# A decoder layer on one core: q and k reordered to (dimension, head), 4 KB rows for the score operands, and a new plan of slots

## The chip, the core and the metric

The kernel runs on one core of a Trainium2 chip. The core has five engines that run side by side and meet at semaphores: PE (TensorE, the matrix products), DVE (VectorE), ACT (ScalarE), POOL (GpSimd) and SP (SyncE, which here only issues transfers). Sixteen DMA engines move data between the chip's memory and the on-chip buffer of 128 partitions (rows). Products land in a second small memory of banks, from which DVE and ACT read. The metric is device time in microseconds (us), lower is better. The kernel before took 328.43 us (median of 3 runs, 327.45 to 328.92).

## The reference, cut to what matters

Two sequences of 256 tokens with 512 features go through one decoder layer:

```
normed = layernorm(x) * g + b
q, k, v = bitlinear(normed, Wq), bitlinear(normed, Wk), bitlinear(normed, Wv)   # rows rounded to 8 bits, weights to -1, 0, 1
q, k = rope(q), rope(k)            # x*cos + concat(-x2, x1)*sin, the halves of 16 dimensions swapped
scores = q k^T / 4; attn = softmax(scores); out = attn v                        # 32 query heads, 8 key heads, 16 dims
x = layernorm(x + bitlinear(out, Wo))
x = layernorm(x + fake_quant(x) @ fake_quant(ctx))                              # ctx: 512 x 512 for each sequence
x = layernorm(x + (silu(x @ Wg) * (x @ Wu)) @ Wd)                               # 4-bit weights, 1376 inner features
```

The change touches how q and k are made and laid out for `scores`, and the order in which the pieces of the whole are issued.

## The kernel before, in words

**The plan.** `make_plan` (L87) writes out one list of steps. Each engine's program walks through this same list in order and issues its own part of every step; so the order of the list is the order of work on every engine, and nothing overtakes anything on one engine.

**The start.** SP issues all loads from one queue: x of the first sequence, the layer norm weights, an identity (`ident`), the attention weights (`w_raw`), x of the second sequence, Wo, then the rope tables (`trig`, L458), small tables, ctx. ACT sums the absolute weights (L790), scales them in place (L798); DVE normalises and rounds the tokens, rounds the weights to ternary into `w_q` (L1093, L1094) and makes `w_swap`, a copy whose 8-column halves of each head are exchanged (L1097), for the rotated part of rope.

**The q/k steps.** Ten steps `qk (b, c)`, five for each sequence b. A step makes 128 of the 640 columns of q and k (c = 4 holds the 8 key heads and comes first). PE makes two products of 128 x 256, by `w_q` and by `w_swap` (L548). DVE multiplies by the rope tables (L1142) and adds the halves (L1161), ACT writes an fp16 high part (L809), DVE the fp16 rest (L1149). For the key step one more copy of each is written in the other order (L808, L1152). SP writes the step to a scratch tensor in memory (L472). After the fifth step of a sequence it waits for all five writes and issues eight loads (L479, L480) that gather `qk_stack`: 4 groups of 16 rows (q high or low against k high or low), 40 heads, 256 tokens. A partition is one of the 16 dimensions, and each head's 256 tokens (512 bytes) come from another place. Rows 64 and 65 take the row maxima later; rows 64 to 127 are cleared by POOL (L989), and the score products already run over all 128 rows.

**The row maxima.** 64 steps `max (s, q, pair)`: s is a set of 8 heads (4 sets for each sequence), q a half of the tokens. PE makes two score products (L594), DVE reduces them (L1208); two banks take turns. After four of them `max_end` splits the 8 maxima in an fp16 high (L1215) and low part (L1216). After both halves `maxT` turns them (PE L602, ACT L871) and SP sends two transfers of 4 KB to rows 64 and 65 of `qk_stack` (L495). The first score product `st` of the set waits for these (L634).

**The slots.** 32 slots z follow. A slot has one step `st` (PE L638, exponent on ACT L877), two of the remaining maxima, in every second slot `pv` (L652), every fourth `norm`. Ahead of the slots MAX_LEAD * 2 = 16 maxima stand in the list. Beside this the slots carry 35 units of weight unpacking: 24 `gu` units in the first GU_SLOTS slots, 11 `down` units after slot 16 + DOWN_FIRST (PE L624 to L627, ACT L857, L769, L784, DVE L1229, L1053, POOL L950). Ten `post` steps of the first sequence (projection, two layer norms, ctx product, from `attn_max` to `x2_T`) are spread from slot 18 to slot 16 + POST_END, and the first 8 `ffn` steps of the first sequence from slot 16 + FFN_FIRST to the last. `spread` (L82) gives the slot of each.

**The tail.** After the slots come the ten post steps of the second sequence; FILL says how many steps of the list `fill` (three `ffn`, `h_end`, three `down_mm` and `down_out` for each of two token tiles of the first sequence) follow each. Then the 11 `ffn` steps and the down products of the second sequence.

**Other order.** The weight scales are split by ACT and POOL (`split`, `ints`, `split_end`; POOL L996, L1006, L1010); SPLIT_END_AT and CTX_REST_AT say after how many of the leading maxima steps the last of these and of the ctx steps stand.

## Time and profile before

| | us |
|---|---|
| median of 3 runs | 328.43 (327.45 to 328.92) |
| the profiled execution | 329.48 |
| its span, first to last instruction | 327.7 |
| busy: PE / DVE / ACT / POOL | 218.4 / 206.6 / 172.1 / 107.0 |
| mean granted PE clock | 0.892 of full speed |

The profile is of one execution. The span leaves 1.78 us of its time outside. Busy times are sums over the span and hide stages: DVE is nearly full in the first half, PE in the last third. The granted clock was at 0.5 from about 56 to 89 us. Read it by stages: up to 36 us the start, to 60 us the q/k steps, to about 85 us the leading maxima, to 237 us the slots, to 278 us the tail's mixed part, then the second sequence's ffn and down products.

### The profile page before, as it was taken

How to read it: one execution, taken by the hardware profiler on the slowest of the kernel's cores; microseconds unless marked ns; L12 is line 12 of the kernel's file. 1: busy time of each engine (PE TensorE's matmuls, PEld its weight loads, DVE VectorE, ACT ScalarE, POOL GpSimd, SP SyncE). 2: the span in 40 equal slices, each digit the busy share in tenths (PEclk: the TensorE clock that was granted, in tenths of full speed). 3: DMA queues.
4: the chain of work that ended last, by engine and by line, in shares of the span. 5: the costliest groups of instructions: out<-in, count | busy, mean ns of one | idle time of the engine just before them, and what ended most of it. 6: DMA issues, size and time to landing. Idle time of an engine off the chain costs nothing.

```text
span 327.7 us, 4185 instructions
## 1 busy us (share of the span) xinstructions
PE 218.4 (67%) x1366; PEld 122.8 (37%) x1366; DVE 206.6 (63%) x476; ACT 172.1 (53%) x286; POOL 107.0 (33%) x114
## 2 busy tenths in 40 slices
PE   0013564046766675676693846999888859999992
PEld 0013453011222222222232224666566314888740
DVE  1899779479498888888867764544336572533233
ACT  1589645842389794976527353877643502233200
POOL 1159899180044442433011121244421220222200
PEclk9999999555599999999876676999979989999998
DMA  7950658999100000000000000000000000000001
GB/s 211 404 223 0 227 197 86 97 145 88 9 3 2 0 1 3 0 3 1 3 0 1 0 0 4 0 3 0 2 0 2 0 1 32 34 2 0 2 25 40
DMA packets 10933, 15.16 MB, mean 46 GB/s; under 512 B 1440, under 2 KB 8512, under 8 KB 10400
## 3 DMA queue, kind: packets, MB, share of 16 engines
q1 hardware_dynamic: 10912, 14.89, 21.0%
q8 instruction: 11, 0.18, 0.2%
q14 instruction: 10, 0.08, 0.1%
HBM read 12.20 MB, written 2.62 MB: 45 GB/s over the span
## 4 chain that ended last, share of the span: by engine, by line
PE 45%; DVE 29%; DMA 8%; issue 7%; ACT 6%; POOL 2%; SPq 2%; DVEq 0%; ACTq 0%; POOLq 0%
PE dve_bank L716 18%; PE dve_bank L739 4%; DMA qk_stack<-qk_scratch 4%; DVE mrow L1208 4%; DVE region_a L1229 4%; PE pv_bank L739 3%; PE pv_bank L652 3%; DVE mhalf L1215 3%; PE dve_bank L594 3%; DVE stats L1028 2%; DMA qk_stack<-maxT 2%; PE st_bank L624 2%; DMA ident<-cst 2%; DVE nibbles L1053 2%; PE dve_bank L548 2%
## 5 line engine op out<-in xcount | busy, mean ns | idle before, releaser
L716 PE MATMUL dve_bank<-tern,w_gu 128*128 128x256 f16 (+1 forms) x528 | 62.0, 279 | 0.4 <-DVEq L1311 0.4
L1208 DVE TENSOR_REDUCE mrow<-dve_bank 128x2 f32<-128x512 f32 x64 | 43.0, 688 | 22.5 <-PE dve_bank L594 20.5
L716 PEld LDWEIGHTS dve_bank<-tern,w_gu 128*128 128x128 f16 (+1 forms) x528 | 53.3, 103 | 10.3 <-DVEq L1311 1.4
L950 POOL TENSOR_TENSOR w_gu<-region_a,w_gu 128x512 f16<-128x512 f32 (+1 forms) x24 | 26.6, 1108 | 59.6 <-ACT w_gu L784 59.6
L594 PE MATMUL dve_bank<-qk_stack 128*128 128x256 f16 x128 | 29.0, 327 | 23.1 <-DMA qk_stack<-qk_scratch 8.8
L877 ACT ACTIVATE probs<-st_bank 128x1024 f32<-128x1024 f32 x32 | 32.6, 1019 | 20.6 <-PE st_bank L638 20.6
L962 POOL TENSOR_TENSOR rstd<-mv,small 128x1 f32<-128x1 f32 x16 | 9.3, 579 | 80.8 <-DVE mv L1031 80.3
L1229 DVE TENSOR_TENSOR region_a<-nib,st_bank 128x512 f32<-128x512 bf16 (+2 forms) x35 | 22.5, 643 | 12.3 <-ACT nib L857 11.1
L1307 DVE SCALAR_TENSOR_TENSOR trig<-trig,dve_bank 128x256 f32<-128x256 f32 (+1 forms) x22 | 9.3, 421 | 31.6 <-ACT trig L922 31.4
L522 PE MATMUL act_bank<-ident,tmp 128*128 128x128 bf16 x48 | 5.9, 261 | 34.8 <-DVE tmp L1122 24.8
L857 ACT ACTIVATE nib<-st_bank 128x512 bf16<-128x512 f32 (+2 forms) x35 | 19.8, 565 | 13.2 <-PE st_bank L627 12.9
L594 PEld LDWEIGHTS dve_bank<-qk_stack 128*128 128x128 f16 x128 | 10.7, 106 | 42.4 <-DVE mrow L1208 18.3
L942 POOL TENSOR_TENSOR region_a<-trig,region_a 128x256 f16<-128x256 f32 (+1 forms) x22 | 15.0, 682 | 27.0 <-ACT region_a L775 26.4
L769 ACT ACTIVATE nib<-nibbles 128x512 bf16<-128x512 int32 (+2 forms) x35 | 20.9, 596 | 4.4 <-DVE nibbles L1053 4.4
L950 POOL TENSOR_TENSOR qk_stack<-region_a,qk_stack 128x512 f16<-128x512 f32 (+1 forms) x10 | 12.0, 1198 | 33.6 <-ACT qk_stack L784 33.6
L638 PE MATMUL st_bank<-qk_stack 128*128 128x512 f16 x64 | 20.7, 407 | 2.7 <-DMA qk_stack<-maxT 2.1
L922 ACT ACTIVATE trig<-dve_bank,small 128x256 f32<-128x256 f32 (+1 forms) x22 | 10.4, 474 | 21.3 <-PE dve_bank L716 21.2
L624 PE MATMUL st_bank<-z_rows,onehot 128*128 128x512 bf16 (+2 forms) x35 | 13.9, 398 | 11.2 <-DVE region_a L1229 11.2
L652 PE MATMUL pv_bank<-probs,v_rows 128*32 128x512 f32 x128 | 17.0, 604 | 1.2 <-ACT probs L877 1.2
L984 POOL TENSOR_SCALAR w_gu<-probs,gixf 128x128 bf16<-128x128 f32 x19 | 17.0, 893 | 1.8
L522 PEld LDWEIGHTS act_bank<-ident,tmp 128*128 128x128 bf16 x48 | 3.5, 112 | 37.5 <-issue 19.6
L775 ACT ACTIVATE region_a<-trig 128x256 f16<-128x256 f32 (+1 forms) x22 | 9.1, 414 | 14.6 <-DVEq L1310 14.6
(172 smaller groups left out, 425.6 us busy)
## 6 DMA issues: line engine op xcount, KB each, us to landing
w_gu<-ctx SPq DMA_DIRECT2D x2, 1024.0 KB, 11.2
qk_stack<-qk_scratch SPq DMA_DIRECT2D x8, 256.0 KB, 9.0
region_a<-wT SPq DMA_DIRECT2D x1, 1536.0 KB, 8.7
state<-x SPq DMA_DIRECT2D x2, 512.0 KB, 6.4
region_a<-woT SPq DMA_DIRECT2D x1, 1024.0 KB, 11.6
out<-state SPq DMA_DIRECT2D x4, 256.0 KB, 2.0
packed_down<-qd SPq DMA_DIRECT2D x1, 768.0 KB, 7.6
w_gu<-qg SPq DMA_DIRECT2D x1, 688.0 KB, 5.0
```

The lines of the kernel that those rows point to most:

```text
L594: last = pe.matmul(dve_bank[k][:, e * S:(e + 1) * S], qk_stack[:, b, h, q * P:(q + 1) * P], qk_stack[:, b, HEADS + h // REP, :], start=Tru ...
L624: pe.matmul(st_bank[0:kk, 2 * a, 0:nn], onehot[:, col, 0:kk], zeros, start=True, stop=False)
L638: last = pe.matmul(st_bank[:, 2 * a + e, :], qk_stack[:, b, HEADS + h // REP, kc * P:(kc + 1) * P], qk_stack[:, b, h:h + 2, :], start=True ...
L652: last = pe.matmul(pv_bank[32 * pair:32 * pair + 32, :], v_rows[:, TPB * b + kc, g0 + pair // 2, :], probs[:, n % 2, pair * 2 * S:(pair + ...
L716: last = pe.matmul(dve_bank[k][0:w, m * S:(m + 1) * S], lhs, rhs[:, c, tokens], start=(c == 0 and n == 0), stop=(c == DC - 1 and n == 2))
L739: last = pe.matmul(bank[:, :], lhs[0:w, j, tokens], rhs, start=(j == 0 and n == 0), stop=(j == FC - 1 and n == 2))
L769: act.activation(nib16[0:kk, n % 2, 0:nn], nibbles[0:kk, n % 2, 0:nn], ACT.Copy).then_inc(nib_ready, 1)
L857: act.activation(nib16[0:kk, n % 2, 0:nn], st_bank[0:kk, 2 * a, 0:nn], ACT.Copy).then_inc(centred_ready, 1)
L877: act.activation(probs[:, n % 2, part * 4 * S:(part + 1) * 4 * S], st_bank[:, 2 * a:2 * a + 2, :].rearrange("p a n -> p (a n)"), ACT.Exp). ...
L950: pool.tensor_tensor(low, w_f32[0:kk, n % 2, 0:nn], high, ALU.subtract).then_inc(low_w, 1)
L1208: dve.tensor_reduce(mrow[:, q, 0, 2 * pair:2 * pair + 2], dve_bank[k][:, :].rearrange("p (e k) -> p e k", e=2), AX.X, ALU.max).then_inc(ba ...
L1229: dve.tensor_tensor(dst, nib16[0:kk, n % 2, 0:nn], st_bank[0:kk, 2 * a + 1, 0:nn], ALU.mult).then_inc(pair_free[a], 1)
```

## The change

- The columns of q and k in a block of 128 are ordered (dimension, head of 8), not (head, dimension). ACT reorders while scaling into `w_turn` (six instructions where there were three). DVE rounds into `w_qk`, blocks 192 wide, whose last 64 columns repeat the first 64; so the exchanged halves of rope are the same 128-wide window moved by 64, and one copy of 1280 elements replaces two.
- The rope tables are loaded by eight transfers of 16 rows (32 KB each) on ACT's own queue ahead of its other work, not by one of 256 KB on SP's.
- The key step is written once; L808 and L1152 go. The scratch tensor has planes [2, 128, 256], and with the new order the 8 heads of one dimension are 4 KB in one piece.
- The gathering is in three parts with semaphores of their own: after the second step of a sequence the keys (4 loads of 64 KB) and the first set of 8 query heads (4 loads of 64 KB), after the fifth the other three sets (4 loads of 192 KB). PE waits at set 0 and at set 1 for its own part.
- In `max_end` the high part is made by `tensor_tensor(max)` of the row with itself in place of `tensor_copy`.
- The plan: MAX_LEAD 8 to 10, SPLIT_END_AT 4 to 11, CTX_REST_AT 12 to 6, GU_SLOTS 16 to 17, POST_END 8 to 10, DOWN_FIRST 4 to 2, FFN_FIRST 8 to 10, and FILL.

```diff
-MAX_LEAD = 8
-SPLIT_END_AT = 4
-CTX_REST_AT = 12
-GU_SLOTS = 16
+MAX_LEAD = 10
+SPLIT_END_AT = 11
+CTX_REST_AT = 6
+GU_SLOTS = 17
-POST_END = 8
-DOWN_FIRST = 4
-FFN_FIRST = 8
+POST_END = 10
+DOWN_FIRST = 2
+FFN_FIRST = 10
-FILL = (1, 1, 0, 2, 1, 1, 1, 1, 1, 2)
+FILL = (2, 1, 1, 3, 0, 1, 0, 1, 1, 3)
...
-            sp.dma_start(trig[:, :, :], cst[:, P:P + 2 * S]).then_inc(in_trig, 16)
...
-                    n = 2 if c == QKC - 1 else 1
-                    sp.dma_start(scratch[b, c:c + n].rearrange("c p a t -> p c (a t)"),
-                                 qk_halves[b][:, c:c + n, :, :].rearrange("p c a t -> p c (a t)")).then_inc(scratch_ready, 16)
-                    if halves % QKC == 0:
-                        sp.wait_ge(scratch_ready, 16 * halves)
-                        for r, a, kc in ((0, 0, QKC - 1), (1, 0, QKC), (2, 1, QKC), (3, 1, QKC - 1)):
-                            dst = qk_stack[DH * r:DH * (r + 1), b, :, :]
-                            src = scratch[b, :, :, a, :].rearrange("c (j d) t -> d (c j) t", d=DH)
-                            sp.dma_start(dst[:, 0:HEADS, :], src[:, 0:HEADS, :]).then_inc(stack_ready[b], 16)
-                            sp.dma_start(dst[:, HEADS:, :], src[:, kc * KV:(kc + 1) * KV, :]).then_inc(stack_ready[b], 16)
+                    part = 0 if c == QKC - 1 else 1 if c == 0 else 2
+                    sp.dma_start(scratch[b, c].rearrange("a p t -> p a t"), qk_halves[b][:, c, :, :]).then_inc(scratch_ready[b][part], 16)
+                    rows = [(r, qk_stack[DH * r:DH * (r + 1), b, :, :]) for r in range(4)]
+                    if c == 0:
+                        sp.wait_ge(scratch_ready[b][0], 16)
+                        for r, dst in rows:
+                            sp.dma_start(dst[:, HEADS:, :].rearrange("d j t -> d (j t)"),
+                                         scratch[b, QKC - 1, r % 2].rearrange("(d j) t -> d (j t)", d=DH)).then_inc(stack_ready[b][0], 16)
+                        sp.wait_ge(scratch_ready[b][1], 16)
+                        for r, dst in rows:
+                            sp.dma_start(dst[:, 0:SET, :].rearrange("d j t -> d (j t)"),
+                                         scratch[b, 0, r // 2].rearrange("(d j) t -> d (j t)", d=DH)).then_inc(stack_ready[b][0], 16)
+                    if c == QKC - 2:
+                        sp.wait_ge(scratch_ready[b][2], 16 * (QKC - 2))
+                        for r, dst in rows:
+                            sp.dma_start(dst[:, SET:HEADS, :].rearrange("d (c j) t -> d c (j t)", j=SET),
+                                         scratch[b, 1:QKC - 1, r // 2].rearrange("c (d j) t -> d c (j t)", d=DH)).then_inc(stack_ready[b][1], 16)
...
-                    if i == (SETS * b, 0, 0):
-                        pe.wait_ge(stack_ready[b], 16 * 8)
+                    if q == 0 and pair == 0 and s % SETS < 2:
+                        pe.wait_ge(stack_ready[b][s % SETS], 16 * (8 if s % SETS == 0 else 4))
...
+            for j in range(SET):
+                act.dma_start(trig[j::SET, :, :].rearrange("d a t -> d (a t)"), cst[0:DH, P:P + 2 * S]).then_inc(in_trig, 16)
...
-                    for n, (a, e) in enumerate(((WQ, WK), (WK, WV), (WV, WALL))):
-                        last = act.activation(w_raw[:, :, a:e], w_raw[:, :, a:e], ACT.Copy, scale=wscale[:, n:n + 1])
+                    for kc in range(DC):
+                        act.activation(turned[:, kc, 0:QKC - 1, :, :], raw[:, kc, 0:QKC - 1, :, :], ACT.Copy, scale=wscale[:, 0:1])
+                    act.activation(turned[:, :, QKC - 1, :, :], raw[:, :, QKC - 1, :, :], ACT.Copy, scale=wscale[:, 1:2])
+                    act.activation(w_raw[:, :, WV:WALL], w_raw[:, :, WV:WALL], ACT.Copy, scale=wscale[:, 2:3]).then_inc(w_scaled, 1)
...
-                    if c == QKC - 1:
-                        act.activation(qk_halves[b][:, c + 1, 1, :], tmp[:, n % 2, 1, 0:S], ACT.Copy)
...
-                    link(dve.tensor_copy(dst[:, :, :, 0, :], src[:, :, :, 1, :]), dve.tensor_copy(dst[:, :, :, 1, :], src[:, :, :, 0, :]))
+                    link(dve.tensor_copy(w_qk[:, :, P:QKW], w_qk[:, :, 0:HALF]))
...
-                    link(dve.tensor_copy(mhalf[:, q, 0, :], mrow[:, q, 0, :]))
+                    link(dve.tensor_tensor(mhalf[:, q, 0, :], mrow[:, q, 0, :], mrow[:, q, 0, :], ALU.max))
```

## Rows read from the trace of the kernel before

**Rows 1.** The page's part 4: shares of the chain of waits by engine.

```profile
PE 45%; DVE 29%; DMA 8%; issue 7%; ACT 6%; POOL 2%; SPq 2%; DVEq 0%; ACTq 0%; POOLq 0%
```

**Rows 2.** Busy by stretch: stretch, length, each engine's us, PE clock, DMA share, GB/s.

```profile
10.00:20.00 10.00, 1.50 (x10) 1.20 (x10) 8.97 (x28) 6.67 (x11) 2.02 (x3) 1.00 1.03 401
60.00:70.00 10.00, 2.62 (x10) 0.82 (x10) 3.82 (x12) 9.05 (x8) 5.21 (x4) 0.50 0.97 138
100.00:120.00 20.00, 13.12 (x76) 4.94 (x73) 17.57 (x34) 17.19 (x31) 8.75 (x8) 1.00 0.00 1
```

**Rows 3.** The chain of waits, two of its pieces: start, us, what.

```profile
53.98 12.76 DMA qk_stack<-qk_scratch
78.65 6.62 DMA qk_stack<-maxT
```

**Rows 4.** Instructions in order of time, 60 to 90 us: start, us, engine, line [idle before].

```profile
67.46 2.68 DVE L1208 TENSOR_REDUCE mrow<-dve_bank 128x2 f32<-128x512 f32 x4 [6.08 <-PE dve_bank L594]
...
70.01 2.78 POOL L1010 TENSOR_TENSOR s_rows<-region_a 32x1376 bf16<-32x1376 f32 x1 [0.18 <-ACT region_a L849]
70.18 2.64 DVE L1215 CAST mhalf<-mrow 128x8 f16<-128x8 f32 x1
...
85.31 1.03 PE L638 MATMUL st_bank<-qk_stack 128*128 128x512 f16 x2 [2.09 <-DMA qk_stack<-maxT]
...
88.52 0.69 DVE L1208 TENSOR_REDUCE mrow<-dve_bank 128x2 f32<-128x512 f32 x1 [4.22 <-PE dve_bank L594]
```

**Rows 5.** Busy by stretch, 2 us while the gathering loads run.

```profile
58.00:60.00 2.00, 0.00 (x0) 0.00 (x0) 1.83 (x10) 1.30 (x2) 0.00 (x0) 0.50 1.30 98
```

**Rows 6.** The page's part 6: transfers by size, median us from issue to landing.

```profile
qk_stack<-qk_scratch SPq DMA_DIRECT2D x8, 256.0 KB, 9.0
```

**Rows 7.** Instructions in order of time, 0 to 36 us.

```profile
4.31 0.83 SPq L458 DMA_DIRECT2D trig<-cst  x1
...
7.83 0.23 DVE L1070 CAST ident<-ident 128x128 bf16<-128x128 f32 x1 [6.52 <-DMA ident<-cst]
...
11.43 1.91 ACT L790 ACTIVATE probs<-region_a 128x2048 f32<-128x2048 f32 x1 [9.42 <-DMA region_a<-wT]
...
19.98 3.23 ACT L798 ACTIVATE region_a<-region_a,small 128x2048 f32<-128x2048 f32 x3 [0.50 <-DVE small L1077]
...
28.83 1.76 DVE L1093 TENSOR_SCALAR tern<-region_a 128x3072 bf16<-128x3072 f32 x1
...
31.62 1.03 DVE L1097 COPY tern<-tern 128x1280 bf16<-128x1280 bf16 x2
```

**Rows 8.** Instructions in order of time, 35 to 60 us: the key step's extra part.

```profile
40.26 0.42 DVE L1152 TENSOR_TENSOR w_gu<-tmp,w_gu 128x256 f16<-128x256 f32 x1
```

**Rows 9.** DVE's groups by line: shapes, count, busy us, mean ns, idle before.

```profile
L1215 DVE CAST mhalf<-mrow 128x8 f16<-128x8 f32 x16 | 10.1, 630 | 0.3
...
L1216 DVE TENSOR_TENSOR mhalf<-mrow,mhalf 128x8 f16<-128x8 f32 x16 | 4.4, 273 | 0.5
```

**Rows 10.** One line's answer: instructions, duration ns min/median/max.

```profile
L1215 DVE CAST mhalf<-mrow x16: 165/172/2641, 70.2 to 198.7; 128x8 f16<-128x8 f32 x16
```

**Rows 11.** Instructions in order of time, 100 to 150 us: two around one max_end.

```profile
118.63 1.20 POOL L950 TENSOR_TENSOR w_gu<-region_a,w_gu 128x512 f16<-128x512 f32 x1 [1.27 <-ACT w_gu L784]
...
118.85 1.00 DVE L1216 TENSOR_TENSOR mhalf<-mrow,mhalf 128x8 f16<-128x8 f32 x1
```

**Rows 12.** Busy by stretch: slots 18 to 23, slots 24 to 31, the mixed tail.

```profile
157.80:199.40 41.60, 25.15 (x117) 10.20 (x114) 29.94 (x70) 19.96 (x33) 6.04 (x7) 0.75 0.00 0
199.40:237.90 38.50, 36.91 (x273) 24.31 (x273) 16.15 (x38) 27.31 (x49) 14.19 (x15) 0.96 0.01 2
240.26:278.37 38.11, 31.51 (x179) 18.11 (x178) 21.27 (x53) 11.41 (x23) 6.81 (x10) 0.91 0.02 8
```

**Rows 13.** PE in order of time, 200 to 284 us.

```profile
250.47 2.82 PE L716 MATMUL dve_bank<-tern,w_gu 128*96 128x256 f16 x24
...
267.83 1.46 PE L739 MATMUL pv_bank<-region_a 128*128 128x512 f16 x3 [3.74 <-DVE state L1321]
```

**Rows 14.** The chain of waits, its last long pieces.

```profile
278.53 28.82 PE dve_bank L716 x264
307.36 14.26 PE dve_bank L739 x66
```

More of the change, by code:

```diff
@@ L24 @@
 WALL = (HEADS + 2 * KV) * DH
+HALF = P // 2
+QKW = P + HALF
 SET = 8
@@ L1202, in _ @@
                     unpack(1)
-                    dve.wait_ge(scratch_ready, 16 * QKC * B)
+                    for b in range(B):
+                        for g, count in enumerate((1, 1, QKC - 2)):
+                            dve.wait_ge(scratch_ready[b][g], 16 * count)
                     dve.wait_ge(abank_done, taken["onehots", 2, 2])
```

47 lines of the change are left out of this document (22 added, 25 removed).

## The prediction, made before the changed kernel was run

> **What bounds the kernel now.** I read the chain of waits first, because it says where a saving would reach the end. It is 45% PE, 29% DVE and 8% DMA [rows 1]: two engines take turns as the bound, and transfers hold a part nothing else fills. The table of stretches then shows which engine has which stage. From 10 to 20 us DVE is busy 8.97 of 10, from 100 to 120 us 17.57 of 20, with ACT at 17.19 just behind; from 60 to 70 us DVE does only 3.82 of 10 and PE 2.62 [rows 2]. That hole is the first thing the change aims at. The chain puts two transfers in and behind it: the gathering of `qk_stack`, 12.76 us from the last issue to landing, and the first transfer of maxima, 6.62 us for 8 KB [rows 3]. The order of time shows what DVE loses by them: it sat idle 6.08 us before the first maximum at 67.46, thus from 61.38; and 4.22 us before 88.52, of which PE's first `st` waited 2.09 us for the transfer of maxima [rows 4]. From 278.53 on PE runs without a gap (28.82 + 14.26 us) [rows 14]; nothing in the change makes that part shorter, so all must be won before it, and what is won before it reaches the end whole, since from 90 us on the loads are in and the engines wait only for each other.
>
> **The change part by part.** All terms are against the profiled execution, 329.48 us (span 327.7 and 1.78 around it); it lies 1.05 above the median of 328.43. I apply the sum to the median.
>
> *1. Rope tables on ACT's queue.* Eight issues; SP's issue of the same table took 0.83 us [rows 7], so at most 6.6 us, on an engine that waits until 11.43 for the weights with 9.42 us idle before it [rows 7]: hidden. The bytes are not hidden. The 256 KB stood behind Wo in the queue; now they move beside x, the norm weights and `ident`, and DVE's serial chain of the start hangs on `ident` (it waited 6.52 us and began at 7.83) [rows 7]. 256 KB cost 0.65 us at the 401 GB/s of 10 to 20 us [rows 2], and 1.3 us at half that. Bounds 0 (they slip into gaps) and +1.3; I take +0.9, nearer the rate bounds since the engines are loaded then.
>
> The Trainium skill ("DMA: Bandwidth & Descriptors", section "Queues, rings and completion order") says that a DMA engine alternates between the queues of two issuers packet by packet. By that rule the tables do not wait behind x; all of their time would fall on the start, +0.65 to +1.3. No run shown so far has a second queue.
>
> *2. Scaling and rounding the weights.* ACT: 3.23 us for 3 instructions becomes six: 2048 elements at the same rate plus three more starts. A pass over 2048 elements takes 1.91 [rows 7], which leaves 0.66 for each of the two of 512, some 0.2 of it the start; so I take +0.6; if writing in steps of 32 bytes halves the rate, +3.8. DVE needs the result at 28.83 only, ACT had it at 19.98 + 3.23 = 23.2 [rows 7]: cover of 5.6 us, both ends hidden on that path. DVE: the rounding of 3072 elements is cut in 2560 + 512 (twice, +0.2 for two starts); the copy of 2 x 1280 (1.03 us) becomes one of 1280, half, -0.5. Sum -0.3; bounds -0.7 and +0.7 (the long windows lose the fast rate, or ACT's later casts delay the last tokens).
>
> *3. The q/k steps.* The key step loses one ACT copy and DVE's L1152 (0.42 us [rows 8], a little of it overlapped with its neighbours, say 0.35), twice. DVE and ACT hand each step to the other, so it is on the path: -0.7, bounds -1.0 and 0.
>
> *4. The gathering.* Before, 1.25 MB a sequence in pieces of 512 B at 98 GB/s with all engines loaded [rows 5]; a load of 256 KB took 9.0 us [rows 6]. Now the same bytes in pieces of 4 KB, and in three parts. The first maximum needs only keys and set 0 of sequence 0: ready about 2 us (a step) after the key step's 40.26 + 0.42 [rows 8], loaded with eight issues of at most 0.83 us behind them. At 401 GB/s [rows 2] the 512 KB take 1.3 us, at the old 98 GB/s 5.4 us: landed by 48 to 55, while DVE cannot start before 61.38. The other sets of sequence 0 (768 KB, 2 to 8 us) start near 50 and are wanted 8 maxima after the first, near 67. Sequence 1 is 12 more issues; SP waits for write landings between them, so its queue is late by some 4 us, but no one needs it before slot 6. At both ends of the rate the wait is gone, so the idle 6.08 us goes: -6.1. The other bound is 0, if something else holds the first maximum; what is next late there is DVE itself (`ints` ends at 61.38) and it is already in the number.
>
> *5. The first transfer of maxima.* Its 6.62 us [rows 3] are shared with sequence 1's gathering, which will be over by then. PE's wait of 2.09 us goes: -2.1. The rest of the 4.22 us is PE doing `st` and a first unit at half clock, and stays. Bounds -4.2 and 0.
>
> *6. Stalls against GpSimd.* At 70.18 a cast of 8 elements took 2.64 us, ending with POOL's L1010 (70.01 + 2.78) [rows 4]; its usual time is 0.172 [rows 10]. In all, L1215 took 10.1 us in 16, that is 7.3 over 16 x 0.172 [rows 9, 10]. Two moves. First, the start of the maxima by 6 us moves `max_end` onto POOL's L996 (2.8 us, now under DVE's idle time), and SPLIT_END_AT moves L1010 away from it: one stall for one stall, 0, bounds -2.5 and +2.8. Second, the `tensor_copy` becomes a `tensor_tensor`. The rows bound its worth by -7.3 and 0. The `tensor_tensor` beside it, L1216, was free of it in most places (mean 273 ns [rows 9]), but once it began while POOL's L950 ran it took 1.00 us [rows 11]: it was short because the cast before it had done the waiting. I take 0.
>
> The Trainium skill ("SBUF — State Buffer", section "Who interferes with whom") speaks against this edit: a DVE instruction with two SBUF inputs waits for a GpSimd instruction that reads SBUF, just as a copy in a two-port mode does. L950 and L1010 both read SBUF. By the rule the edit saves 0; by the reading that only the cast is held, 7.3.
>
> *7. Four more maxima in the lead.* 20 before slot 0 where 16 were; 4 x 0.67 and a `max_end` of 0.4 are 3.1 us of DVE [rows 4], taken out of slots 22 and 23. Up to 155 us DVE is the bound, so every slot is 3.1 later relative to the lead's start, and this is paid back only where the maxima were: slots 22 and 23 had DVE at 29.94 of 41.60 [rows 12], so not all comes back. I take +1.2, bounds 0 and +3.1. The gu units over 17 slots are the same work, 0.
>
> *8. Post steps over 8 slots, ffn over 6.* `spread` puts the ten post steps in slots 18 to 25 (were 18 to 23) and eight ffn steps in slots 26 to 31 (were 24 to 31, one each); down units start at slot 18 instead of 20. Slots 18 to 23 took 41.60 us with PE 25.15 and DVE 29.94 busy, at a clock of 0.75: no engine is full, the serial chain of the post steps sets the pace. Slots 24 to 31 took 38.50 with PE 36.91 busy [rows 12]. Taking two slots of plain attention (38.50 / 8 less an ffn step of 2.82 [rows 13], about 2 us each) out of the full stretch and into the gaps saves 3.8 if the gaps hold it; if each added slot costs as the six did (6.9), it is 2 x 6.9 - 3.8 = +10.0. The holes, 41.60 - 29.94 = 11.7 us, are wide against 4 us of work, so I take -2.0.
>
> *9. FILL.* The mixed tail took 38.11 us with PE 31.51 busy: 6.6 us of holes, 3.74 of them where PE waited for DVE's L1321 to free the bank before the second tile's down product [rows 12, 13]. Now all three ffn steps go ahead of the projection, all of the first tile's down product stands behind it, and its `down_out` two steps earlier, in `ln_round`; the wait is over before PE comes there, and L1321's three instructions are out of the last layer norm's way. What is late next is that norm's own chain. -2.5, bounds -6.6 and 0.
>
> Sum: +0.9 - 0.3 - 0.7 - 6.1 - 2.1 + 0 + 1.2 - 2.0 - 2.5 = -11.6. 328.43 - 11.6 = 316.8, given as 317.
>
> **The rivals.**
>
> *A, the plan gives nothing.* Terms 7 to 9 cancel: the layer norm chains are serial through POOL and ACT and swallow the fillers. Then -8.3, 320. For it: clock 0.75 and no full engine in slots 18 to 23 [rows 12]. Against: the 3.74 us hole has one plain cause [rows 13].
>
> *B, the cast alone was held by GpSimd.* The edit frees DVE of most of 7.3 us in stages where it is the bound: some 6 more, 311. Against it stands the 1.00 us of L1216 [rows 11].
>
> *C, the two transfer waits come back as others.* The maxima start on time but meet the split of the scales: POOL's L996 and L1010 both hold a `max_end`, and the first unit waits for the scale rows, which come later by SPLIT_END_AT. Then 2.8 and 2.5 are paid and the 2.1 of term 5 is not won: 317 + 7.4, 324.
>
> *D, slower.* The post chain's pace is set per slot, so stretching it over 8 slots costs the +10.0 of term 8, in slots 24 and 25, where neither maxima nor ffn steps fill PE and its clock stays down. With 3.1 of the lead not returned and nothing from FILL: -8.3 + 3.1 + 10.0 = +4.8, 333. With -8.3 + 3.1 = -5.2 before it and 3.8 saved by it, it decides from the point where an added slot costs over (5.2 + 3.8) / 2 = 4.5 us. Against: the tail shows the same ten steps done in 38.11 us with 31.51 of PE work beside them [rows 12], so the chain does take filling.
>
> That the change doesn't do what it says: the 128-row products with cleared rows are in the kernel before already and give 0.
>
> **How the numbers follow.** Forecast (most of 1 to 9) 0.55; A 0.22; B 0.08; C 0.08; D 0.07. About 0.5%, or 1.6 us, is what a measurement of this kernel tells from no change. Faster: forecast, A, B and most of C, 0.88; same: the upper edge of C and mixtures with D, 0.05; slower: D, 0.07. The range reaches over A and C to 325, and down to 310 for B with the lower bounds of 5 and 9; D and the far ends are left out.
>
> **What would show it.** Right: DVE's first maximum near 61 us with under 1 us idle before it; gathering loads landing in under 5 us; the first `st` near 80 with no wait for `maxT`; the L1215 row's successor still with some instructions of about 1 us; slots 18 to 31 in 78 us or less; PE's long last piece beginning near 267. Wrong: `ident` landing later than 9.5; a first maximum after 64; L1215's mean near 0.17 us (B); slots 24 and 25 at 6 us or more each (D); a hole before the second tile's down product.

## The result and the profile after

| kernel | median, us | range of 4 runs | ratio to before, 95% |
|---|---|---|---|
| before | 328.68 | 327.45 to 329.81 | |
| changed | 320.28 | 319.40 to 325.84 | 0.9736 [0.9681, 0.9792] |

The change saves 8.4 us by the medians, 2.6% by the ratio. The forecast was 317 us, the range 310 to 325. The changed kernel's profiled execution was a slow one (325.84 us, granted clock 0.898), so the ratio leaves it out, the median of the other three being 319.55 us. The rows below are those of the same kernel profiled a second time: 321.81 us, span 320.0, clock 0.913. Against the profiled 329.48 of before that is -7.7.

The page's busy line (part 1) and its shares of the chain of waits (part 4) come first. The chain has lost half of its DMA (8% before [rows 1]), and ACT, 6% before, is at 11%.

```profile
PE 219.2 (68%) x1366; PEld 122.8 (38%) x1366; DVE 209.1 (65%) x475; ACT 173.8 (54%) x287; POOL 105.8 (33%) x114
PE 43%; DVE 31%; ACT 11%; issue 8%; DMA 4%; POOL 1%; SPq 1%; DVEq 0%; POOLq 0%; ACTq 0%
```

The table of stretches, with columns as in [rows 2]; the last three lines are cut close to those of [rows 12]: slots 18 to 25, the slots from there to 31, and the mixed tail.

```profile
60.00:70.00 10.00, 3.63 (x14) 0.81 (x13) 9.48 (x26) 8.80 (x8) 3.51 (x2) 0.50 0.59 127
100.00:120.00 20.00, 13.34 (x77) 4.74 (x77) 18.05 (x35) 16.44 (x29) 8.28 (x7) 1.00 0.01 1
153.70:196.10 42.40, 27.89 (x132) 11.61 (x131) 30.05 (x69) 26.29 (x44) 9.40 (x10) 0.80 0.00 1
196.10:230.50 34.40, 32.43 (x250) 22.39 (x248) 14.89 (x34) 21.34 (x39) 10.48 (x12) 0.95 0.01 2
233.00:270.40 37.40, 30.97 (x179) 17.66 (x178) 20.93 (x53) 11.29 (x23) 6.71 (x10) 0.92 0.02 8
```

From 60 to 70 us DVE now does 9.48 us of work where it did 3.82: the hole that the gathering left is closed. The instructions in order of time show that, and what came instead (line L1217 is L1208 of before, L1224 and L1225 are L1215 and L1216; compare [rows 4]).

```profile
63.57 2.68 DVE L1217 TENSOR_REDUCE mrow<-dve_bank 128x2 f32<-128x512 f32 x4
66.29 0.17 DVE L1224 TENSOR_TENSOR mhalf<-mrow 128x8 f16<-128x8 f32 x1
66.40 2.79 POOL L1009 TENSOR_TENSOR region_a<-region_a 96x1376 f32<-96x1376 f32 x1 [9.72 <-ACT region_a L858]
66.49 2.72 DVE L1225 TENSOR_TENSOR mhalf<-mrow,mhalf 128x8 f16<-128x8 f32 x1
76.00 2.78 POOL L1023 TENSOR_TENSOR s_rows<-region_a 32x1376 bf16<-32x1376 f32 x1 [4.13 <-ACT region_a L862]
76.07 2.73 DVE L1225 TENSOR_TENSOR mhalf<-mrow,mhalf 128x8 f16<-128x8 f32 x1
84.69 1.06 PE L648 MATMUL st_bank<-qk_stack 128*128 128x512 f16 x2
87.24 0.69 DVE L1217 TENSOR_REDUCE mrow<-dve_bank 128x2 f32<-128x512 f32 x1 [1.09 <-PE dve_bank L604]
```

The first maximum starts without any idle time before it, and the first `st` without a wait for `maxT`. But an operation on 8 elements takes 2.7 us twice, each time from just after GpSimd's instruction begins until it ends. Before, there was one of these.

Reading the same events off every profile gives the balance that the rest of this document uses. An event is where an instruction starts: slot n is the first `st` product of slot n, "last piece" is PE's long ffn piece ([rows 14]).

```
profiled execution     first max  slot 0  slot 18  slot 31  last piece
before                   67.46     85.31   157.82   236.10   278.53
changed                  63.57     84.69   153.65   228.73   270.44
difference               -3.9      -0.6    -4.2     -7.4     -8.1
layout_only              63.27     80.94   151.79   229.34   273.35
plan_only                68.17     86.75   157.58   232.25   273.74
before_parts             61.85     79.54   151.86   230.13   272.63
parts_plan               61.88     83.00   152.23   227.30   268.53
noturn                   61.25     82.36   153.04   228.01   269.66
old_fill                 61.91     83.02   153.80   228.13   270.55
pool_pieces              61.84     79.99   148.77   223.17   265.04
```

The kernels in the lower rows are those of the experiments below. The row of old_fill is also a caution. Up to the first maximum it does the same work as the changed kernel, and yet its first maximum stands 1.66 us earlier. First two of PE's steps in the changed kernel, then in old_fill, and old_fill's first maximum:

```profile
42.12 1.92 PE L558 MATMUL dve_bank<-rowT,tern 128*128 128x256 bf16 x8
44.25 1.82 PE L558 MATMUL dve_bank<-rowT,tern 128*128 128x256 bf16 x8
```

```profile
41.86 1.04 PE L558 MATMUL dve_bank<-rowT,tern 128*128 128x256 bf16 x8
43.24 1.04 PE L558 MATMUL dve_bank<-rowT,tern 128*128 128x256 bf16 x8
61.91 2.68 DVE L1217 TENSOR_REDUCE mrow<-dve_bank 128x2 f32<-128x512 f32 x4
```

DVE's first q/k product starts at 38.71 and 38.70. Then the third and fourth q/k steps' eight products take 1.92 and 1.82 us in one profile and 1.04 in the other, at a granted clock of 1.00 in both. So a difference of up to 1.7 us before the first maximum, read off two single profiles, is not yet an effect of an edit.

After the last piece begins almost nothing changed: 29.22 us for its 264 products and 14.27 for the 66 of the down product, against 28.82 and 14.26.

### The profile page after: what moved, and what is told of

It is laid out like the page before. It is cut to its first block, busy times and chain, and to the rows that moved or that the text cites. A ratio compares the mean times of both kernels' runs of the same rounds, so it can differ in the third digit from the quotient of the medians.

```text
span 324.0 us, 4193 instructions
## 1 busy us (share of the span) xinstructions
PE 221.7 (68%) x1354; PEld 123.0 (38%) x1366; DVE 208.8 (64%) x475; ACT 173.8 (54%) x287; POOL 105.9 (33%) x114
## 4 chain that ended last, share of the span: by engine, by line
PE 43%; DVE 30%; ACT 11%; issue 8%; DMA 4%; POOL 1%; SPq 1%; another core or an unknown queue 1%; DVEq 0%; POOLq 0%; ACTq 0%
PE dve_bank L726 16%; DVE mrow L1217 6%; PE dve_bank L749 4%; DMA region_a<-woT 4%; DVE region_a L1238 4%; DVE mhalf L1225 3%; PE pv_bank L749 3%; PE dve_bank L604 3%; PE pv_bank L662 3%; DVE nibbles L1066 2%; PE st_bank L648 2%; DVE stats L1041 2%; PE dve_bank L558 2%; DVE mhalf L1224 2%; DVE state L1050 2%
## 5 line engine op out<-in xcount | busy, mean ns | idle before, releaser
L726 PE MATMUL dve_bank<-tern,w_gu 128*128 128x256 f16 (+1 forms) x528 | 59.2, 273 | 2.4 <-DVEq L1320 1.2
L726 PEld LDWEIGHTS dve_bank<-tern,w_gu 128*128 128x128 f16 (+1 forms) x528 | 52.1, 100 | 10.1 <-issue 2.0
L1217 DVE TENSOR_REDUCE mrow<-dve_bank 128x2 f32<-128x512 f32 x64 | 42.8, 688 | 14.4 <-PE dve_bank L604 12.2
L963 POOL TENSOR_TENSOR w_gu<-region_a,w_gu 128x512 f16<-128x512 f32 (+1 forms) x24 | 26.3, 1098 | 61.2 <-ACT w_gu L794 61.2
L604 PEld LDWEIGHTS dve_bank<-qk_stack 128*128 128x128 f16 x128 | 10.5, 106 | 36.8 <-DVE mrow L1217 22.3
L963 POOL TENSOR_TENSOR qk_stack<-region_a,qk_stack 128x512 f16<-128x512 f32 (+1 forms) x10 | 11.7, 1170 | 31.4 <-ACT qk_stack L794 31.2
L662 PE MATMUL pv_bank<-probs,v_rows 128*32 128x512 f32 x128 | 19.5, 686 | 1.2 <-ACT probs L890 1.2
L634 PE MATMUL st_bank<-z_rows,onehot 128*128 128x512 bf16 (+2 forms) x31 | 12.8, 412 | 9.6 <-DVE region_a L1238 9.5
```

The costliest lines, as they stand in the source:

```text
L604: last = pe.matmul(dve_bank[k][:, e * S:(e + 1) * S], qk_stack[:, b, h, q * P:(q + 1) * P], qk_stack[:, b, HEADS + h // REP, :], start=Tru ...
L662: last = pe.matmul(pv_bank[32 * pair:32 * pair + 32, :], v_rows[:, TPB * b + kc, g0 + pair // 2, :], probs[:, n % 2, pair * 2 * S:(pair + ...
L726: last = pe.matmul(dve_bank[k][0:w, m * S:(m + 1) * S], lhs, rhs[:, c, tokens], start=(c == 0 and n == 0), stop=(c == DC - 1 and n == 2))
L963: pool.tensor_tensor(low, w_f32[0:kk, n % 2, 0:nn], high, ALU.subtract).then_inc(low_w, 1)
L1217: dve.tensor_reduce(mrow[:, q, 0, 2 * pair:2 * pair + 2], dve_bank[k][:, :].rearrange("p (e k) -> p e k", e=2), AX.X, ALU.max).then_inc(ba ...
```

## The experiments

All kernels were timed beside the kernel before, four runs each. Where a profile is spoken of, it is that of the profiled run.

### The changed kernel again

No edit.

> The changed kernel once more, for a profile that is comparable. Its first profile had 325.8 us, its other three runs 319.4 to 321.0. Expected 319.5 to 320.5 us. If the first profile's start is the rule, DVE's first q/k product stands at 38.8 us (37.5 before) and the first maximum at 63.7 (67.5 before); the 6 us between the profiles would then have to be found behind 90 us.

Measured: 321.23 us (319.03 to 321.81), ratio 0.9752 [0.9678, 0.9826]. It gives the profile above. Slot 0 was the surprise: not 80, as the forecast had it, but 84.69.

### The change in two halves: layout_only and plan_only

```diff
 # layout_only, against the changed kernel
-MAX_LEAD = 10; SPLIT_END_AT = 11; CTX_REST_AT = 6; GU_SLOTS = 17
-POST_END = 10; DOWN_FIRST = 2; FFN_FIRST = 10
-FILL = (2, 1, 1, 3, 0, 1, 0, 1, 1, 3)
+MAX_LEAD = 8; SPLIT_END_AT = 4; CTX_REST_AT = 12; GU_SLOTS = 16
+POST_END = 8; DOWN_FIRST = 4; FFN_FIRST = 8
+FILL = (1, 1, 0, 2, 1, 1, 1, 1, 1, 2)
 # plan_only: the same lines the other way, against the kernel before
```

> The new layout and the gathering in three parts with the old plan of slots. Theory 1 (layout and plan each give about half): the first maximum starts 3.7 us earlier than before, the first st about 4 us earlier, and 323 to 325 us. Theory 2 (the layout's gain of 6.1 + 2.1 reaches the end and the plan gives nothing): 320 to 321. Theory 3 (the slower start eats the layout's gain, the plan gives all): 327 to 329.

> The kernel before with the new plan of slots. Theory 1: 324 to 325. Theory 2: 328 to 329. Theory 3: 320 to 321. The 20 leading maxima stand behind the old wait for the gathering, so the first st comes 3 us later than before (88 us).

Measured: layout_only 323.81 us (321.93 to 325.04), ratio 0.9838 [0.9759, 0.9916]; plan_only 323.52 (322.09 to 325.33), ratio 0.9837 [0.9758, 0.9915]. Each half alone is worth 1.6% or 5 us, the two together 2.6%, where the sum would be 3.3%; the intervals do not separate these two, so the overlap is read from the table above. The layout wins 4.2 us at the first maximum. The plan loses 1.4 us up to slot 0 and wins from slot 18 on: slots 18 to 31 take 78.3 us before, 77.6 with the layout, 74.7 with the plan. At slot 0 the halves would add to -2.9 and measure -0.6; at the last piece to -10.0 and measure -8.1. The overlap lies in the lead, from the first maximum to slot 0: 17.85 us before, 17.67 with the layout, 18.58 with the plan, and 21.12 with both, 2.7 more than the halves add to. The rows show what these 2.7 us are. Each half alone has one `max_end` there that waits for a long instruction of GpSimd until it ends, as the kernel before has. First layout_only, then plan_only:

```profile
66.09 2.79 POOL L1009 TENSOR_TENSOR region_a<-region_a 96x1376 f32<-96x1376 f32 x1 [9.48 <-ACT region_a L858]
66.19 2.71 DVE L1225 TENSOR_TENSOR mhalf<-mrow,mhalf 128x8 f16<-128x8 f32 x1
```

```profile
78.13 2.73 DVE L1216 TENSOR_TENSOR mhalf<-mrow,mhalf 128x8 f16<-128x8 f32 x1
```

The layout starts the maxima early enough to meet GpSimd's first long subtraction, but has the second one early, at 71.85, where it holds a `max_end` for 0.84 us only. The plan moves the second subtraction to 78.05, onto a `max_end`, but starts the maxima at 68.17, after the first is over (64.75 + 2.79). Only together do they meet both.

### Only the gathering in three parts: before_parts and parts_plan

```diff
 # against the kernel before; keys and set 0 first, the other sets after
-                    if halves % QKC == 0:
-                        sp.wait_ge(scratch_ready, 16 * halves)
-                        ...8 loads, 4 of 256 KB and 4 of 64 KB
+                    if c == 0:
+                        sp.wait_ge(scratch_ready[b][0], 16)
+                        ...4 loads dst[:, HEADS:, :]
+                        sp.wait_ge(scratch_ready[b][1], 16)
+                        ...4 loads dst[:, 0:SET, :]
+                    if c == QKC - 2:
+                        sp.wait_ge(scratch_ready[b][2], 16 * (QKC - 2))
+                        ...4 loads dst[:, SET:HEADS, :]
 # parts_plan: that, and the new plan
```

> The kernel before, old layout with pieces of 512 B and old plan; only the gathering is cut in three parts and starts after the second step, with PE waiting at sets 0 and 1. If starting earlier is what removes the wait, the parts for set 0 (512 KB at 98 GB/s, 5.4 us) are there by about 53 us, DVE's first maximum starts near 61.5, and the time falls by 4 to 6 us to 323 to 325 (no slower start here). If the 4 KB pieces are needed, the gathers of 512 B still crowd the engines until about 62 us and later, the wait moves to set 1 or to the first transfer of maxima, and the gain is under 3 us.

> The old layout (pieces of 512 B, rope tables and weight scaling as before) with the gathering in three parts and the new plan of slots: the changed kernel without its reordering. Theory 1 (the reordering is not needed and costs 1 to 1.5 us at the start): DVE's first maximum at 61.8 us (63.6 in the changed kernel), first st at 83, 319 to 320 us, that is 1.5 below the changed kernel. Rival (the 4 KB pieces are worth something once the plan is denser): equal to or above the changed kernel's 321.2.

Measured: before_parts 323.98 us (322.18 to 324.80), ratio 0.9842 [0.9749, 0.9935]; parts_plan 320.80 (320.12 to 324.99, three of the four at or below 321.27), ratio 0.9736 [0.9659, 0.9813]. These are the times of layout_only and of the changed kernel, without the new order of dimensions and heads. The pieces are still 512 bytes, and yet the loads land as quickly; first the changed kernel's, then those of before_parts (the pages' part 6: size, median us to landing), then its first maximum:

```profile
qk_stack<-qk_scratch SPq DMA_DIRECT2D x8, 192.0 KB, 5.6
qk_stack<-qk_scratch SPq DMA_DIRECT2D x16, 64.0 KB, 2.3
```

```profile
qk_stack<-qk_scratch SPq DMA_DIRECT2D x8, 192.0 KB, 5.9
qk_stack<-qk_scratch SPq DMA_DIRECT2D x16, 64.0 KB, 2.4
61.85 2.68 DVE L1219 TENSOR_REDUCE mrow<-dve_bank 128x2 f32<-128x512 f32 x4
```

So the wait did not need larger pieces to go: it went because keys and set 0 are fetched three steps earlier and by themselves. That a load then lands sooner has mostly to do with the bytes beside it: of a sequence's loads 768 KB are now issued together where it was 1.25 MB, 0.6 of it, and they land in 5.9 us instead of 9.0, 0.66 of it. The early start and the smaller batch were not tried apart. The first maximum is 1.7 us before that of the changed kernel; but old_fill, which has the whole layout, has it at 61.91, so this is PE's two slow steps shown above and not the layout's price.

### The weights written in the old order: noturn

```diff
-        turned = w_turn.rearrange("p (k c d j) -> p k c j d", k=DC, c=QKC, j=SET)
+        turned = w_turn.rearrange("p (k c j d) -> p k c j d", k=DC, c=QKC, j=SET)
```

> The changed kernel, but ACT writes the scaled q and k weights in their old order, without steps of 32 bytes (the reordering is left out, so the heads are mixed). If the step in the write is what makes ACT's five instructions take 5.3 us, they take 2.5 + 0.6, the evacuation of the third token tile comes 2.2 us earlier, the first maximum 1 to 1.5 us earlier (62.3), and the time falls by as much, to 320. If it is only the number of instructions, ACT still takes 5 us and nothing moves.

The kernel leaves the reordering out, so its heads are mixed. Measured: 319.80 us (318.41 to 324.25, three of the four at or below 320.61), ratio 0.9679 [0.9578, 0.9781]; 1.4 below the changed kernel's 321.23, which the ranges do not separate. The trace is clearer on ACT. First the changed kernel in order of time, then noturn:

```profile
21.14 4.14 ACT L812 ACTIVATE w_gu<-region_a,small 128x512 f32<-128x512 f32 x4 [0.34 <-DVE small L1090]
25.08 1.17 ACT L813 ACTIVATE w_gu<-region_a,small 128x512 f32<-128x512 f32 x1
32.02 0.58 ACT L769 ACTIVATE rowT<-act_bank 128x512 bf16<-128x512 bf16 x1
44.07 0.75 DVE L1155 SCALAR_TENSOR_TENSOR tmp<-dve_bank,small,corr 128x512 f32<-128x512 f32 x1 [1.82 <-PE dve_bank L558]
```

```profile
20.60 2.56 ACT L812 ACTIVATE w_gu<-region_a,small 128x512 f32<-128x512 f32 x4 [0.34 <-DVE small L1090]
23.07 0.71 ACT L813 ACTIVATE w_gu<-region_a,small 128x512 f32<-128x512 f32 x1
29.68 0.58 ACT L769 ACTIVATE rowT<-act_bank 128x512 bf16<-128x512 bf16 x1
61.25 2.68 DVE L1217 TENSOR_REDUCE mrow<-dve_bank 128x2 f32<-128x512 f32 x4
```

Writing in steps of 32 bytes, ACT takes 4.14 us for the four instructions of 512 elements instead of 2.56, and 1.17 instead of 0.71 for the next. That is 1.8 us up to L815, and with the 0.5 by which ACT began later it stands before every instruction behind them: the third token tile's transposed rows leave their bank at 32.02, not 29.68. The chain of waits goes over ACT here (11% of the span, 5% in noturn). But little of it reaches the first maximum. DVE's first q/k product is at 38.17 in noturn and 38.70 in old_fill, the first maximum at 61.25 and 61.91: of the 0.66 us between them 0.53 were there before the q/k steps. The other 1.7 us between noturn and the changed kernel are PE's two slow steps. They stand in five of the seven profiles of kernels that write in steps of 32 bytes (not in old_fill and pool_pieces) and in none of the seven others. Whether ACT's lateness favours them is open.

### GpSimd's two long instructions in four pieces: pool_pieces

```diff
-                    pool.tensor_tensor(s_rest[0:96, :], s_f32[0:96, :], s_part[0:96, :], ALU.subtract).then_inc(s_rest_ready, 1)
+                    for m0 in range(0, INTER, INTER // 4):
+                        ins = pool.tensor_tensor(s_rest[0:96, m0:m0 + INTER // 4], ..., ALU.subtract)
+                        if m0 + INTER // 4 < INTER:
+                            done(ins)
+                    ins.then_inc(s_rest_ready, 1)
 # and the subtraction into s_rows[64:96] in the same way
```

> The changed kernel with POOL's two long subtractions of the scales (L1009 and L1023, 2.79 us each) cut in four of 344 columns each. Theory (DVE's max_end waits for the GpSimd instruction that is running): each of the two 2.73 us instructions of max_end shrinks to 0.9 or less, the first st comes 3.5 us earlier (81.2), and the time falls by about 3 us to 318. Rival (the scale rows are what the first unit waits for, so the order behind does not move): first st earlier, but the second st and the time as before, 321.

Measured: 317.26 us (316.25 to 318.29), ratio 0.9636 [0.9569, 0.9703]: 3.0 and 4.0 below the changed kernel's two medians, 2.9 below old_copy, which ran beside it. In order of time:

```profile
64.56 0.17 DVE L1234 TENSOR_TENSOR mhalf<-mrow 128x8 f16<-128x8 f32 x1
64.67 3.57 POOL L1010 TENSOR_TENSOR region_a<-region_a 96x344 f32<-96x344 f32 x4 [8.12 <-ACT region_a L858]
64.77 0.76 DVE L1235 TENSOR_TENSOR mhalf<-mrow,mhalf 128x8 f16<-128x8 f32 x1
73.29 0.63 DVE L1234 TENSOR_TENSOR mhalf<-mrow 128x8 f16<-128x8 f32 x1
79.99 1.06 PE L648 MATMUL st_bank<-qk_stack 128*128 128x512 f16 x2
```

GpSimd takes 3.57 us for the same work instead of 2.79, and DVE is let in after the first of the pieces. Slot 0 is at 80.0, 4.7 us earlier. Of these, 1.7 lie before the first maximum (61.84 in this profile): they are PE's two slow steps, which this profile does not have, and not the pieces. The 3.0 between it and slot 0 are the two holds. This stretch is the steadiest number of the case: 21.11 or 21.12 us in all six profiles that have the gathering in parts, the longer lead and the uncut instructions (the changed kernel, parts_plan, noturn, old_copy, old_fill, old_slots), and 18.15 in the two with these pieces alone, pool_pieces and parts_plan_pieces.

### The copy in max_end: old_copy

```diff
-                        link(dve.tensor_tensor(mhalf[:, q, 0, :], mrow[:, q, 0, :], mrow[:, q, 0, :], ALU.max))
+                        link(dve.tensor_copy(mhalf[:, q, 0, :], mrow[:, q, 0, :]))
```

> The changed kernel with tensor_copy back in max_end. By the forecast (both forms wait) the two lines of max_end take 17 us in sum as in the changed kernel (17.3), and the time is the same within 0.3%. By rival B (the copy alone is held) the sum rises by up to 7 us and the time with it.

Measured: 320.12 us (319.17 to 321.05), ratio 0.9722 [0.9656, 0.9789]. By line (count, busy us, mean ns, idle before), first the changed kernel, then old_copy:

```profile
L1225 DVE TENSOR_TENSOR mhalf<-mrow,mhalf 128x8 f16<-128x8 f32 x16 | 11.4, 712 | 0.5
L1224 DVE TENSOR_TENSOR mhalf<-mrow 128x8 f16<-128x8 f32 x16 | 5.9, 366 | 0.3
```

```profile
L1225 DVE TENSOR_TENSOR mhalf<-mrow,mhalf 128x8 f16<-128x8 f32 x16 | 9.7, 605 | 0.5
L1224 DVE CAST mhalf<-mrow 128x8 f16<-128x8 f32 x16 | 7.9, 495 | 0.3
```

17.3 us with the `tensor_tensor`, 17.6 with the cast: the hold does not care which of the two it is, and moves between them with the moment at which GpSimd begins. old_fill, with the `tensor_tensor`, has even the same split as old_copy (7.8 and 9.7 us). The kernel before had 14.5 for the pair [rows 9].

### The same pieces on parts_plan: parts_plan_pieces

The edits of parts_plan and of pool_pieces together.

> Old layout, gathering in three parts, new plan, and POOL's two long subtractions in four each. If the two gains are separate (1.7 us at slot 0 for the start, 4.7 for the pieces), slot 0 starts at 78.5, and the time is 1 below pool_pieces' 317.3: 316. If the phases fall differently (a max_end under another instruction of POOL), it stays at 317 to 318.

Measured: 318.10 us (317.03 to 318.86), ratio 0.963 [0.9583, 0.9678], 0.8 above pool_pieces and inside its range. Between parts_plan and this kernel the pieces give 2.7 us, and slot 0 comes at 80.2 instead of 83.0.

### The old FILL: old_fill

```diff
-FILL = (2, 1, 1, 3, 0, 1, 0, 1, 1, 3)
+FILL = (1, 1, 0, 2, 1, 1, 1, 1, 1, 2)
```

> The changed kernel with the old FILL. By the forecast's term 9 it is 2.5 us slower. By what the profile of the changed kernel shows (from the last norm to x2_split 36.8 us with either FILL, the chain being the bound) the stretch from slot 31 to the second sequence's ffn grows from 41.7 by 0.5 to 1 us, and the time by as much, less than the runs can tell.

Measured: 320.82 us (320.55 to 321.54), ratio 0.9719 [0.9677, 0.9760], the changed kernel's time. The hole that the new FILL was to close is back in it, and costs nothing that the end can see (last piece at 270.55 and 270.44). In order of time, first old_fill:

```profile
232.40 0.28 DVE L1248 RECIPROCAL recip<-dve_bank 128x8 f32<-128x8 f32 x2 [2.61 <-PE dve_bank L673]
259.59 1.11 PE L749 MATMUL pv_bank<-region_a 128*128 128x512 f16 x3 [3.74 <-DVE state L1330]
267.19 1.29 DVE L1306 TENSOR_TENSOR tern<-tmp,tern 128x512 f16<-128x512 f32 x2 [4.10 <-ACT tern L924]
```

Then the changed kernel:

```profile
233.00 0.28 DVE L1248 RECIPROCAL recip<-dve_bank 128x8 f32<-128x8 f32 x2 [2.61 <-PE dve_bank L673]
252.30 1.14 DVE L1330 SCALAR_TENSOR_TENSOR state<-pv_bank,small,state 128x512 f32<-128x512 f32 x1 [0.15 <-PE pv_bank L749]
256.35 0.33 DVE L1289 TENSOR_SCALAR small<-small 128x1 f32<-128x1 f32 x2 [0.51 <-DVE state L1050]
263.85 0.88 PE L707 MATMUL act_bank<-ident,state 128*128 128x128 f32 x4 [2.83 <-DVEq L1301]
267.79 1.29 DVE L1306 TENSOR_TENSOR tern<-tmp,tern 128x512 f16<-128x512 f32 x2 [4.05 <-ACT tern L924]
```

From the reciprocal behind the last attention slot to the split of `x2` (L1306) it is 34.79 us with either FILL (the expectation said 36.8), and 34.7 in the kernel before (240.50 to 275.18). That chain of post steps and layer norms decides when the last piece starts. PE's 3.74 us hole stood beside the chain. With the new FILL it is gone, PE waits 2.83 us at another place of the same chain (L707, for DVE's layer norm), and DVE does `down_out`'s L1330 ahead of the norm.

### The old slots for the post and ffn steps: old_slots

```diff
-POST_END = 10; DOWN_FIRST = 2; FFN_FIRST = 10
+POST_END = 8; DOWN_FIRST = 4; FFN_FIRST = 8
```

> The changed kernel with the old places of the post, down and ffn steps (POST_END 8, DOWN_FIRST 4, FFN_FIRST 8). If the placing of these steps is what makes slots 18 to 31 shorter (75.0 us in the changed kernel, 77.5 with the whole old plan), they take 77.5 and the time is 2.5 us up, 323.7. If it is the lead of 20 maxima, which takes 8 maxima fewer out of the slots 22 and 23, they stay near 75.

Measured: 323.43 us (321.65 to 325.94), ratio 0.9800 [0.9733, 0.9866], 2.2 above the changed kernel, though the ranges touch. Slots 18 to 31 take 77.9 us in it and 75.1 in the changed kernel. The difference of 2.9 shrinks to 1.0 at the last piece (271.48 against 270.44) in these two profiles: old_slots came to slot 18 0.7 earlier, and the stretch behind slot 31 is 40.6 and 41.7 us.

### A version from the findings: pieces_all

The experiments point to cutting GpSimd's other instructions that read SBUF too. This is parts_plan_pieces with each of the 35 subtractions for weight units (L963 of the changed kernel, mostly 1.16 to 1.28 us) in two halves:

```diff
-                pool.tensor_tensor(low, w_f32[0:kk, n % 2, 0:nn], high, ALU.subtract).then_inc(low_w, 1)
+                half = nn // 2
+                done(pool.tensor_tensor(low[:, 0:half], w_f32[0:kk, n % 2, 0:half], high[:, 0:half], ALU.subtract))
+                pool.tensor_tensor(low[:, half:nn], w_f32[0:kk, n % 2, half:nn], high[:, half:nn], ALU.subtract).then_inc(low_w, 1)
```

> parts_plan_pieces with POOL's 35 subtractions of weight rests (L950 of the kernel before) in two halves each as well. In the slots max_end is held some 1.0 us about nine times; with halves of 0.7 us each hold falls below 0.7 and the two lines of max_end from 14 us to 10 or less, DVE being the bound to 150 us: 2 us faster than parts_plan_pieces. Rival: 35 more instructions make POOL busy more of the time, so more instructions of DVE are held, shorter: no change.

Measured: 312.96 us (312.43 to 313.54), ratio 0.9472 [0.9425, 0.9519]. It beats the changed kernel by 7 to 8 us and the kernel before, timed beside it, by 17. Its groups for `max_end`, and the busy line of its page:

```profile
L1238 DVE CAST mhalf<-mrow 128x8 f16<-128x8 f32 x16 | 5.2, 325 | 0.3
L1239 DVE TENSOR_TENSOR mhalf<-mrow,mhalf 128x8 f16<-128x8 f32 x16 | 4.8, 302 | 0.5
PE 218.2 (70%) x1366; PEld 121.4 (39%) x1366; DVE 201.6 (65%) x476; ACT 171.9 (55%) x286; POOL 114.6 (37%) x155
```

Against parts_plan_pieces the pair fell from 14.2 us (8.3 + 5.9) to 10.0, and DVE's busy time between slot 0 and slot 18 from 60.5 us to 56.3. GpSimd is busy 6.6 us longer in all (108.0 to 114.6), and the kernel is 5.1 us faster, with no run of one within the range of the other.

## Why the prediction was right, and where its sum was off

The forecast (faster through the end of the gathering wait and the placement) held: -8.4 us against -11.6, inside the range, 3 us above the value. The mechanisms are those it named, but the sum came out near in part by luck. It had FILL and the second hold wrong, and gains that it did not have in slots 0 to 17 made up for them. Step by step:

*1. Rope tables.* `ident` came at 8.36 instead of 7.83, but this says nothing of the tables: it lies between 7.83 and 8.34 in the six profiles of kernels that do not move them, and between 7.86 and 8.52 in the eight that do. What the move delays is the weights behind. The second sum of weights on ACT (L806, L794 before), which waits for the load of Wo, starts at 15.34 to 15.84 in the six and at 16.41 to 17.04 in the eight, and DVE waits 0.25 to 0.56 us for its result, where it did not wait. In the changed kernel:

```profile
16.95 1.91 ACT L806 ACTIVATE probs<-region_a 128x2048 f32<-128x2048 f32 x1 [0.63 <-DMA region_a<-woT]
20.53 0.16 DVE L1087 TENSOR_TENSOR small<-dve_bank,small 128x4 f32<-128x4 f32 x1 [0.56 <-PE dve_bank L539]
```

DVE's first q/k product is 1.2 us later (38.71, was 37.53), 0.5 with `ident` and 0.65 behind it. The term had +0.9 with an upper bound of +1.3: a good size by another way than the one it reasoned on.

*2. Weights.* On DVE 0 instead of -0.3: from its layer norm of the second pair of tiles to the first q/k product 16.71 us in both kernels. On ACT **mis-sized**: the step took +0.6 and had named +3.8 as the price if steps of 32 bytes halve the rate; ACT took 5.5 us where it was 3.1, +2.4. The cover it counted on held, as DVE's rounding starts at 30.02, behind ACT's end at 26.6. The other path, "ACT's later casts delay the last tokens", was taken: the third tile's rows come 3.5 us later than before (32.02, was 28.51). Yet where PE is not slow this is caught up within the q/k steps (old_fill against noturn, 0.1 us). Up to the first maximum the first three terms were to give -0.1; DVE would have been free for it at 61.38 and was at 63.57, +2.2. Of this 1.2 are term 1's, 0 term 2's, -0.65 term 3's and 1.66 PE's two slow steps, which no term had.

*3. The q/k steps.* Right, -0.65. From DVE's first q/k product to where it is free for the first maximum it is 23.85 us before, 23.83 in parts_plan and 24.16 in before_parts, which all have L1152 [rows 8], and 23.08 to 23.21 in noturn, pool_pieces and old_fill, which do not.

*4. The gathering.* Right, -6.1: the 6.08 us of idle time are gone, and the loads land in 2.3 and 5.6 us. But it is the parts that do it and not the 4 KB, as before_parts shows (-5.6 at the first maximum). The step's own argument allowed this: it found the wait gone at the old 98 GB/s too.

*5. The first transfer of maxima.* Right: no wait at the first `st`, and 1.09 us instead of 4.22 before the maximum behind it.

*6. Stalls against GpSimd.* **At its upper bound.** "One stall for one stall, 0" with +2.8 above it: the start of the maxima moved onto L1009, as said, but L1023 did not get out of the way: it came later, at 76.00, and the longer lead put a `max_end` at 76.07. The two take 5.45 us, where it was one of 2.64, +2.8; the pair over the whole kernel took 17.3 us instead of 14.5, and cutting the two GpSimd instructions took 3.0 us out of the lead. Rival C named this and had 0.08; the waits on transfers with which it was joined did not come, which is why the time is not C's. On the cast the step was right: 17.6 us and 17.3.

The rule of the Trainium skill ("SBUF — State Buffer", section "Who interferes with whom") that was weighed there held: the trace agrees, by the 2.72 us of a DVE instruction with two SBUF inputs under GpSimd's L1009.

*7. Four more maxima.* DVE did 3 more reductions between the first maximum and slot 0 (17 to 20, 2.1 us; against layout_only 16 to 20, 2.8). Slots 0 to 17 then took 69.0 us instead of 72.5, with 8.4 us of DVE's idle time in them instead of 13.1. Not all of this is the lead's. With the same slots 0 to 17 the changed kernel, parts_plan, noturn and old_fill took 69.0, 69.2, 70.7 and 70.8 us, at a mean granted PE clock of 0.98, 0.98, 0.96 and 0.96 in the stretch; the kernel before had 0.95. At 0.99, layout_only with the old lead took 70.85 and pool_pieces with the new one 68.8. So some 2 us there go with the plan and up to 1.8 with the clock, on single profiles. The +1.2 was too dark, but no kernel changed the lead alone.

*8. Post and ffn steps.* Right in size: -2.9 between slots 18 and 31 against old_slots, -2.2 in the medians, -2.0 predicted, with ranges that touch. D's price is refuted. From the first `st` of slot 18 to the first ffn product the six slots of before took 42.8 us (157.82 to 200.66) and the eight of now 44.8 (153.65 to 198.42), so an added slot costs 1.0 us and not 6.9; the point from which D decided was 4.5.

*9. FILL.* **Failed.** Predicted -2.5; the changed kernel's two medians lie 0.5 below and 0.4 above old_fill's, and its last piece starts 0.1 earlier, so the term is 0 within what the runs can tell. The step said "what is late next is that norm's own chain" and gave the hole's worth all the same. The norm's chain was late already: 34.8 us with either FILL and 34.7 before, so the 3.74 us hole lay beside the path that decides and was worth nothing.

Added up by stages of the profiles, measured against forecast: the first maximum -3.9 and -6.2, so 2.3 missing; the lead behind it +3.3 and +1.0, 2.3 missing, the second hold's; slots 0 to 17 -3.55 and 0, a gain outside the sum; slots 18 to 31 -3.2 and -3.9; from there to the last piece -0.7 and -2.5, FILL's; behind it +0.4 and 0. Together 3.9 us are missing (-7.7 against -11.6). The near hit rests on errors of 7.5 us one way and 3.55 the other.

The signs promised under "what would show it" came out so: first maximum 63.57 (near 61 expected, wrong only past 64), loads landing in 2.3 and 5.6 us (under 5 expected), no wait at `st`, its start 84.69 and not 80, slots 18 to 31 in 75.1, the last piece at 270.44 and not 267. One sign of D is there in half: slot 24 takes 3.5 us, but slot 25, with the last post step, 7.9 up to its first ffn product, where 6 or more was the mark; in the kernel before, that last slot took 11.6. The one that missed by most, the start of slot 0, is the one that led to the holds.

What stays open: why PE's third and fourth q/k steps are slow in some profiles, and which `max_end` in the slots meets GpSimd. In the lead it is no matter of chance: in all six profiles named under pool_pieces GpSimd's two start 2.8 and 12.4 us after the first maximum, each onto a `max_end`. In the slots eight operations of 0.8 to 1.2 us remain in every one of these kernels. The pair took 14.5 us before [rows 9], 15.0 in layout_only and in plan_only, 17.3 in the changed kernel and in old_slots.

## What to carry to other kernels

Where a small instruction on the critical engine takes several times its usual time, look at what GpSimd began just before, and cut that into pieces; it costs GpSimd a little and gives the other engine a way in. Before a layout is changed to make transfers bigger, issue the old transfers earlier and in the order in which they are wanted. And a hole in an engine is worth its length only if the chain beside it is shorter: compare the chain's length from a fixed event to the end of the hole in both kernels first. And where two edits together give less than apart, look for an event that only both produce, and compare stretches that repeat to 0.01 us in other kernels rather than starting times that scatter by 1.7.
